# Five reorderings in a decoder layer: value tiles, last down products, turned copies, norm statistics, shift

## What was changed

The last sequence computes its four second-half value tiles in slots 7, 8, 9 and 10, one each. The last iteration's eight down products use four PSUM banks in turn. In iteration 5, ScalarE copies the turned tiles 4 and 5 before it casts hidden tiles 2 and 3. The layer-norm aggregates, reciprocal roots and normalised tiles go by halves of four tiles, and the first token difference waits for slot 46. In the slot in which a new group's shift is made, VectorE subtracts the shift for slot j + 2 first.

```diff
@@ -66,7 +66,7 @@
 def value_parts(s, n):
 
     if s == NS - 1:
-        return {7: (0,), 8: (1, 2), 9: (3,)}.get(n, ())
+        return (n - 7,) if 7 <= n < 11 else ()
     return (n - 4,) if 4 <= n < 8 else ()
 
 
@@ -1442,7 +1442,8 @@
     RESULT_AT = {CK * (g + 1) + 1 + t: ST * g + t for g in range(NS - 2) for t in range(ST)}
     RESULT_AT.update({CK * (NS - 1) + i: ST * (NS - 2) + t for t, i in enumerate((2, 4, 6, 9))})
     RESIDUAL_AT = {CK * (g + 1) - (7 if g < NS - 1 else 4) + t: ST * g + t for g in range(NS) for t in range(ST)}
-    TOKENS_AT = {45: 0, 50: 1, 54: 2, 58: 3}
+    NORMS_AT = {38: (0, 1), 40: (2, 3), 41: (4, 5), 42: (6,), 43: (7,)}
+    TOKENS_AT = {46: 0, 50: 1, 54: 2, 58: 3}
 
     def accs(j):
 
@@ -1567,8 +1568,8 @@
                 ffn.pool_weights(pool, 0, j - 32)
             if 38 <= j < 42:
                 ffn.pool_weights(pool, 1, j - 38)
-            if j == 39:
-                ffn.pool_roots(pool)
+            if j in (37, 40):
+                ffn.pool_roots(pool, (j - 37) // 3)
             if j in TOKENS_AT:
                 pool.wait_ge(sc_ready, NSL)
                 pool.wait_ge(block_done, j)
@@ -1769,12 +1770,13 @@
             if j in CN_AT and CN_AT[j] < LOADED:
                 dve_cn(dve, CN_AT[j])
             if i == CK - 4 and g + 1 < NS:
+                dve_sub(dve, j + 2)
                 dve_shift(dve, g + 1)
             if j and not i:
                 dve_inverse(dve, g - 1)
             if j + LEAD < NSL:
                 dve_maxima(dve, j + LEAD)
-            if j + 2 < NSL:
+            if j + 2 < NSL and (i != CK - 4 or g + 1 == NS):
                 dve_sub(dve, j + 2)
             if j - 1 in TURN_AT:
                 ffn.dve_turned(dve, TURN_AT[j - 1])
@@ -1791,9 +1793,8 @@
                 ffn.dve_weights(dve, 0, 2)
             if j in (36, 39):
                 ffn.dve_stats(dve, (j - 36) // 3)
-            if 40 <= j < 44:
-                ffn.dve_norm(dve, 2 * (j - 40))
-                ffn.dve_norm(dve, 2 * (j - 40) + 1)
+            for t in NORMS_AT.get(j, ()):
+                ffn.dve_norm(dve, t)
             if j in WEIGHTS_AT:
                 ffn.dve_weights(dve, 1, WEIGHTS_AT[j])
         for d in range(DK):
@@ -2108,9 +2109,12 @@
 
     def wait_bank(eng, key):
 
-        if use_ahead[key] is None:
-            return
-        kind, a, b, c = use_ahead[key]
+        if use_ahead[key] is not None:
+            wait_read(eng, use_ahead[key])
+
+    def wait_read(eng, key):
+
+        kind, a, b, c = key
         if kind == "x":
             eng.wait_ge(xt_lo, 2 * NPROD * a + 2 * b + c + 1)
         elif c:
@@ -2130,6 +2134,10 @@
             slot[:, 6].rearrange("p (k c) -> p k c", c=P)
 
     TILES = (4, 5, 6, 7, 0, 1, 2, 3)
+
+    def down_bank(it, n):
+
+        return work[:, 2 + n % 2 if it < NIT - 1 else n % 4, :]
 
     def hidden_order(it):
 
@@ -2197,11 +2205,10 @@
 
     PL = nc.gpsimd
 
-    def pool_roots(pool, s):
-        pool.wait_ge(ve_done, s + 1)
-        for h in range(2):
-            PL.tensor_tensor(rstd[:, ST * h:ST * h + ST], ve[:, ST * h:ST * h + ST], mhalf[:, 0:ST], ALU.pow)\
-                .then_inc(rstd_done, 1)
+    def pool_roots(pool, s, h):
+        pool.wait_ge(ve_done, 2 * s + h + 1)
+        PL.tensor_tensor(rstd[:, ST * h:ST * h + ST], ve[:, ST * h:ST * h + ST], mhalf[:, 0:ST], ALU.pow)\
+            .then_inc(rstd_done, 1)
 
     def pool_tokens(pool, s, n):
 
@@ -2253,7 +2260,8 @@
                 for i in range(4):
                     pool_weights(pool, 2 * it + 2, i)
             if it == HB - 3:
-                pool_roots(pool, 1)
+                for h in range(2):
+                    pool_roots(pool, 1, h)
             if it == HB - 2:
                 for n in range(4):
                     pool_tokens(pool, 1, n)
@@ -2360,12 +2368,11 @@
             act_hidden(act, it, 1)
             if before:
                 act_turned(act, 1, 3)
+                act_turned(act, 1, 4)
             act_hidden(act, it, 2)
             if before:
-                act_turned(act, 1, 4)
+                act_turned(act, 1, 5)
             act_hidden(act, it, 3)
-            if before:
-                act_turned(act, 1, 5)
 
 
     V = nc.vector
@@ -2377,16 +2384,16 @@
         V.memset(wait_pad[:, 4 + h:5 + h], 0.0)
         for t in range(ST * h, ST * h + ST):
             V.bn_stats(stats[:, t, :], xn[:, t, :]).then_inc(st_done, 1)
-        if h:
-            dve.wait_ge(st_done, TH * s + TH)
-            V.memset(wait_pad[:, 6:7], 0.0)
-            for t in range(TH):
-                V.bn_aggr(mv[:, t, :], stats[:, t, :]).then_inc(ag_done, 1)
-            dve.wait_ge(ag_done, TH * s + TH)
-            V.tensor_scalar(ve[:], mv[:, :, 1], LN_EPS, None, ALU.add).then_inc(ve_done, 1)
+        dve.wait_ge(st_done, TH * s + ST * h + ST)
+        V.memset(wait_pad[:, 6:7], 0.0)
+        half = slice(ST * h, ST * h + ST)
+        for t in range(ST * h, ST * h + ST):
+            V.bn_aggr(mv[:, t, :], stats[:, t, :]).then_inc(ag_done, 1)
+        dve.wait_ge(ag_done, TH * s + ST * h + ST)
+        V.tensor_scalar(ve[:, half], mv[:, half, 1], LN_EPS, None, ALU.add).then_inc(ve_done, 1)
 
     def dve_norm(dve, s, t):
-        dve.wait_ge(rstd_done, 2 * s + 2)
+        dve.wait_ge(rstd_done, 2 * s + t // ST + 1)
         V.tensor_scalar(xn[:, t, :], xn[:, t, :], mv[:, t, 0:1], rstd[:, t:t + 1], ALU.subtract, ALU.mult)\
             .then_inc(xn_done, 1)
 
@@ -2451,7 +2458,7 @@
             dve.wait_ge(xs_landed[t // ST], 16 * (it // HB) + 16)
         else:
             dve.wait_ge(acc_done, TH * (it - 1) + n + 1)
-        V.scalar_tensor_tensor(xs[:, t, :], work[:, 2 + n % 2, :], WSCALE, xs[:, t, :], ALU.mult, ALU.add)\
+        V.scalar_tensor_tensor(xs[:, t, :], down_bank(it, n), WSCALE, xs[:, t, :], ALU.mult, ALU.add)\
             .then_inc(acc_done, 1)
 
     def dve_rest(dve, inverse, results, results_stored):
@@ -2585,10 +2592,14 @@
         pe.wait_ge(wd_lo, it + 1)
         tiles = (0, 3) if t < ST else (2, 1)
         pe.wait_ge(hidl_done, 4 * it + max(hidden_order(it).index(q) for q in tiles) + 1)
-        if TH * it + n >= 2:
+        if it == NIT - 1 and n < 2:
+            wait_read(pe, last_in[n])
+        elif it == NIT - 1:
+            pe.wait_ge(acc_done, TH * it + n - 3)
+        elif TH * it + n >= 2:
             pe.wait_ge(acc_done, TH * it + n - 1)
         for f, q in enumerate(tiles):
-            last = three(PE, work[:, 2 + n % 2, :], hid[:, q, 0, c], hid[:, q, 1, c],
+            last = three(PE, down_bank(it, n), hid[:, q, 0, c], hid[:, q, 1, c],
                          wd_part(it, 0)[:, f, :], wd_part(it, 1)[:, f, :], f == 0, f == 1)
         end(("d", it, n), last)
...
```

More of the change, by code:

```diff
@@ L2652, in ffn_programs @@
     return FfnPrograms(sync_x=sync_x, sync_weights=sync_weights, sync_down=lambda sp: load_wd(sp, 0),
-                       sync_rest=sync_rest, pool_roots=lambda pool: pool_roots(pool, 0),
+                       sync_rest=sync_rest, pool_roots=lambda pool, h: pool_roots(pool, 0, h),
                        pool_tokens=lambda pool, n: pool_tokens(pool, 0, n), pool_weights=pool_weights,
```

## The computation

```python
x = x + attn(layernorm(x))            # 16 heads of 32, q and k normalised, window |i-j| <= 16 at even distances
x = x + cross(layernorm(x), ctx)      # softmax((z Wq + bq)(ctx Wk + bk)^T) (ctx Wv + bv), one head of width 512
n = layernorm(x)
x = x + (silu(n @ wg.T) * (n @ wu.T)) @ wd.T     # wg, wu, wd: int32 weights times 1/127, hidden width 1536
```

## Where the time went without the edit

| what | value |
|---|---|
| median of three runs | 1188.18 us (1187.63 to 1188.24) |
| the profiled execution's own time, and its span | 1186.96 us, 1184.8 us |
| TensorE (PE) matmul busy | 1154.3 us, 97% |
| VectorE (DVE) / ScalarE (ACT) / GpSimd (POOL) busy | 865.0 / 548.0 / 430.3 us |
| matmuls started in 718 to 720 us, granted clock | 11, 1.00 |
| matmuls started in 724 to 726, 726 to 728, 728 to 730 us, granted clock | 5, 6, 6, each at 0.50 |
| VectorE's 128x4 operation L1708 at 718.88 us, and the next 128x4 one (L1710) | 1.64 us, 0.16 us |
| GpSimd's first token difference (L2213) | 717.71 us, for 2.78 us |

### Its profile

One profiled execution on the slowest core, in us unless ns is written; L12 is line 12 of the kernel. 1 busy time (PEld: TensorE's weight loads), 2 busy tenths in 40 slices (PEclk: granted clock), 3 DMA queues, 4 the chain that ended last, 5 costly groups with the idle time before them and its releaser, 6 DMA issues.

```text
span 1184.8 us, 17278 instructions
## 1 busy us (share of the span) xinstructions
PE 1154.3 (97%) x6446; PEld 937.6 (79%) x6446; DVE 865.0 (73%) x1344; ACT 548.0 (46%) x862; POOL 430.3 (36%) x383
## 2 busy tenths in 40 slices
PE   8999999999989999999999998999999998999998
PEld 6777678777767888888888886878778887888886
DVE  6676675684684657876687697875899878888875
ACT  5355454455364445554455445544444445444431
POOL 1256665665752300200020041132445842444431
PEclk9899999999989999999999998999999999999999
DMA  8011020200134434333344445523311112511101
GB/s 298 4 29 44 10 63 1 81 37 19 54 108 128 174 119 158 107 107 126 117 149 161 160 160 182 164 81 125 125 54 54 54 54 72 169 50 51 52 19 72
DMA packets 55875, 112.27 MB, mean 95 GB/s; under 512 B 5105, under 2 KB 17393, under 8 KB 54769
## 3 DMA queue, kind: packets, MB, share of 16 engines
q1 hardware_dynamic: 55792, 111.17, 28.3%
HBM read 90.18 MB, written 20.97 MB: 94 GB/s over the span
## 4 chain that ended last, share of the span: by engine, by line
PE 81%; DVE 10%; ACT 3%; issue 3%; POOL 2%; DMA 0%; SPq 0%; ACTq 0%; DVEq 0%
PE work L192 15%; PE work L194 14%; PE work L193 14%; PE score L192 4%; PE score L193 4%; PE score L194 4%; PE score L2575 4%; PE score L2577 4%; PE score L2576 4%; PE score L1173 2%; PE work L2575 2%; PE work L2577 2%; PE work L2576 2%; PE score L1187 1%; PE score L1191 1%
## 5 line engine op out<-in xcount | busy, mean ns | idle before, releaser
L511 POOL TENSOR_TENSOR probs<-probs,band 128x544 f32<-128x544 f32 (+1 forms) x64 | 92.4, 1444 | 85.9 <-ACT probs L642 85.6
L2248 POOL TENSOR_TENSOR hid<-fg,hid 128x512 fp32r<-128x512 f32 x48 | 84.4, 1778 | 106.5 <-ACT hid L2315 106.5
L192 PE MATMUL score<-pt_h,cn_h 128*128 128x512 f32 x256 | 102.1, 399 | 3.0 <-DVE pt_l L1721 3.0
L193 PE MATMUL score<-pt_l,cn_h 128*128 128x512 f32 x256 | 100.9, 394 | 0.0
L192 PE MATMUL work<-x_q_h,ct_h 128*128 128x512 f32 x256 | 100.2, 392 | 0.0
L194 PE MATMUL work<-x_q_h,ct_l 128*128 128x512 f32 x256 | 99.7, 390 | 0.0
L193 PE MATMUL work<-x_q_l,ct_h 128*128 128x512 f32 x256 | 99.7, 389 | 0.0
L2454 DVE SCALAR_TENSOR_TENSOR fx<-work,fx 128x512 f32<-128x512 f32 x96 | 65.7, 685 | 40.3 <-PE work L194 40.2
L192 PE MATMUL work<-wqkv_h,xt_h 128*128 128x512 f32 (+1 forms) x256 | 93.7, 366 | 0.9 <-DVE wqkv_l L850 0.9
L2575 PE MATMUL score<-fxt,w_hl 128*128 128x512 f32 x236 | 92.3, 391 | 1.5 <-DVE fxt L2402 0.8
L1558 POOL TENSOR_TENSOR xr<-xr,bv_row 128x512 f32<-128x512 f32 x16 | 27.9, 1768 | 180.9 <-DMA xr<-x_scratch 180.9
(11 more groups left out here) (258 smaller groups left out, 3184.2 us busy)
## 6 DMA issues: line engine op xcount, KB each, us to landing
ct_raw<-in_ctx_t SPq DMA_DIRECT2D x32, 512.0 KB, 4.7
cn_raw<-in_ctx_n SPq DMA_DIRECT2D x32, 512.0 KB, 4.0
w_stage<-in_wg_t SPq DMA_DIRECT2D x12, 512.0 KB, 3.7
w_stage<-in_wu_t SPq DMA_DIRECT2D x12, 512.0 KB, 3.7
wd_raw<-in_wd_t SPq DMA_DIRECT2D x12, 512.0 KB, 3.8
x_in<-in_x SPq DMA_DIRECT2D x16, 256.0 KB, 2.7
xs<-in_x SPq DMA_DIRECT2D x4, 1024.0 KB, 5.4
x_scratch<-xs SPq DMA_DIRECT2D x4, 1024.0 KB, 4.7
```

The lines of the kernel that those rows point to most:

```text
L192: pe.matmul(out, hi_s, hi_m, start=first, stop=False)
L193: pe.matmul(out, hi_s, lo_m, start=False, stop=False)
L511: PL.tensor_tensor(probs[:, n % 2, :, 0:w], probs[:, n % 2, :, 0:w], band[:, c0:c0 + w].unsqueeze(1).to_broadcast([P, HPG, w]), ALU.mult). ...
L2248: PL.tensor_tensor(hid[:, q, 1, :], g[:, q, :], hid[:, q, 0, :].bitcast(F32), ALU.subtract).then_inc(hidl_done, 1)
```

## On the chip

New time over old: 0.9978, so close to no change.

The change took 1182.86 us, median of 18 runs (1180.42 to 1185.34). In the same 18 rounds the kernel before took 1184.95 us (1182.89 to 1188.24); the 1188.18 us that the prediction started from was the median of its first three. The ratio is 0.9978, 95% interval 0.9970 to 0.9987: by it 2.6 us of 1185 are gained (the two medians differ by 2.1 us).

The account below looks back on a forecast made before the run. The prediction took TensorE, busy 97% of the span, to bound the kernel. Its terms, 2.8 + 2.2 + 1.0 + 0.6 = 6.6 us, gave 1181.6 us, range 1178.4 to 1186.0.

Parts of the forecast that it names:

- TensorE is the limit, only its waits count: Whole kernel: TensorE is busy 97% of the span, so the change wins only where TensorE waits or runs slowly.
- Turned copies ahead of two casts: Middle of the feed-forward part: TensorE waits 2.1 us for turned tiles; copying them before two 0.62 us casts wins 1.0 us.
- Slots 43 to 46: Three TensorE waits there, 3.8 us in all; about 1.0 us expected to stay, 2.8 us won.
- strongest way to slower: Token difference slows VectorE in slots 46 and 47, clock still falls, value tile lengthens self-attention's drain some 3 us: 1191 us.
- The clock behind slot 46: 14 matmuls at granted clock 0.50 take 6.1 us against 3.2; without the waits, 2.9 us at three chances in four: 2.2 us.
- Four banks at the end: TensorE's 1.25 us bank wait becomes a wait for GpSimd's second low part, about 1169.9 instead of 1170.49: 0.6 us.
- Value tiles of the last sequence spread over four slots: The value tiles were counted as nothing in the forecast sum.

## Looking back

### Why the prediction was right in direction and too large in size

The main cause of the measured 2.6 us is the order of ScalarE's copies in iteration 5. With that order changed alone the kernel took 1181.95 us against 1184.77 (ratio 0.9975), and the stage behind it became 2.46 us shorter. The whole change gained no more (ratio 0.9978). The other four reorderings together are worth nothing: up to slot 46 they win 0.9 us, in iteration 2 of the feed-forward part they lose 0.8 us, and the rest is flat. The forecast of 1181.6 us (1178.4 to 1186.0), faster, held the measured 1182.86; but it meant a gain of 6.6 us, from a start of 1188.18 us that lay 3.2 us above the median of 18 runs of the kernel before. That it came so near is in part luck: taken off the median of 1184.95 us, the same sum gives 1178.4 us, 4.5 us too low.

- **"TensorE is the limit, only its waits count": right.** Against a second profile of the kernel before, in which the clock did not fall behind slot 46, the stages of the change differ by -0.94 (cross-attention slots 28 to 48), +0.79 (the feed-forward part up to iteration 5) and -2.45 us (from there on): -2.6 us, which is what the 18 runs measured. The two profiled spans themselves differ by 1.2 us only, because that execution of the change was already 1.4 us later at 257 us, before anything that was changed.
- **Turned copies ahead of two casts, forecast 1.0 us, measured 2.46 us: right mechanism, mis-sized.** The sum went by the length of two casts, 0.62 us each. But the casts stood first in ScalarE's order and themselves waited for VectorE's products. ScalarE's timeline of the kernel before:

```profile
986.41 0.62 ACT L2315 CAST hid<-fg 128x512 fp32r<-128x512 f32 x1 [1.47 <-DVE fg L2439]
986.93 1.06 ACT L2292 CAST fxt<-score 128x512 fp32r<-128x512 f32 x2
...
990.19 0.62 ACT L2315 CAST hid<-fg 128x512 fp32r<-128x512 f32 x1 [2.19 <-DVE fg L2439]
990.71 1.06 ACT L2292 CAST fxt<-work 128x512 fp32r<-128x512 f32 x2
```

  The copies (L2292) inherited idle times of 1.47 and 2.19 us besides the casts, and TensorE's products waited for what is made from them:

```profile
988.38 0.47 PE L2575 MATMUL score<-fxt,w_hl 128*128 128x512 f32 x1 [0.84 <-DVE fxt L2402]
...
992.16 0.47 PE L2575 MATMUL work<-fxt,w_hl 128*128 128x512 f32 x1 [1.28 <-DVE fxt L2402]
```

  Once the copies go first, both waits vanish whole. They are worth more than their 2.12 us, because a matmul row is 0.39 us long while matmuls that do not wait start 0.23 us apart: from start to start the first wait held TensorE for 1.23 us (987.15 to 988.38) instead of 0.23.
- **Slots 43 to 46, forecast 2.8 us, measured 0.9 us: the step that failed.** Of TensorE's three waits there, 3.8 us, it allowed 1.0 us to stay, "part of it from the token difference in its new slot"; its own strongest way to slower had VectorE slowed in slots 46 and 47 by that difference. VectorE's subtraction for slot 46 did come early and its shift did become short, but the moved GpSimd operation of 2.68 us fell exactly on VectorE's low part of slot 46, which took 2.83 us instead of 0.69, and TensorE waited 2.28 us for it. With the first two token differences in slots 50 and 52 that wait was gone and the kernel took 1180.33 us. So the term was right as far as the order on VectorE goes; moving GpSimd's operation by a single slot spent most of it. Some 0.5 us more were lost earlier, between slots 28 and 44: the wait of 1.28 us in front of the last maxima is gone from the list, but the stretch from the third group's maxima to them became only 0.76 us shorter (98.21 to 98.97). A part of that is a new pause, too short to be listed as a wait: the product at 704.66 us starts 0.48 us after the one before it instead of 0.23 us. Its cause stays open.
- **The clock behind slot 46, forecast 2.2 us: not shown.** The forecast read one execution as the rule. Behind its waits in slots 43 to 46 TensorE ran at half its clock in the first profile of the kernel before. The granted clock was 0.50 there in two of three profiles with the old order of these slots, with the same waits in all three, and in none of three with a new order. Whether the new order makes the fall rarer, three profiles against three do not show. Two falls, near 54 and near 350 us, stand in all six profiles. But the executions have other falls, which come and go too, in code that the change leaves alone: the first profile of the kernel before had one at 122 to 126 us that the second had not, and a kernel with only the reorderings of statistics, token differences and shift had one at 80 to 86 us that no other profile has. That kernel, which took 1185.13 us over 12 runs, gained nothing (ratio 1.000, at best 0.999). How often the clock fell behind slot 46 in the runs without a profile stays open; a gain of 2 us from it is not in the times.
- **Four banks at the end, forecast 0.6 us, measured none.** TensorE starts its last down products 3.5 us after GpSimd starts on the low parts, before and after, and waits 1.25 us in both. The forecast had TensorE wait for the second of four low parts, and took for two of them half of the row of four, 2.96 us of 5.92. But the four are not equally long: in the kernel before, the first two took 1.75 and 1.72 us and ended at 1170.39 us, the last two took about 1.3 us each. VectorE's addition that frees the bank ended at 1170.46 us, and TensorE started at 1170.49. The bank and the second low part came free within 0.1 us of each other, so removing one of two equal waits gave nothing.
- **Statistics by half, not priced at all: 0.8 us lost.** The helper that was split serves iteration 2 as well, where TensorE waits for VectorE: its stretch of statistics went from 5.65 to 6.46 us and TensorE's wait from 0.63 to 1.43 us.
- **Value tiles of the last sequence spread over four slots, counted as nothing: right.** From the last stall before them, at 257 us, to the product that ends the stage's last wait, at 349.4 us, the two kernels take 92.27 and 92.22 us.

### What to carry to other kernels

When an engine's instruction waits for another engine, everything behind it in program order inherits that wait: put work that is ready ahead of work that is not, and price the move by the wait that it ends on the limiting engine (here 2.1 us, measured 2.46), not by the blocker's length (here 1.2 us): the idle time in front of the blocker counts too. When a GpSimd operation on SBUF is moved, look at which VectorE operation with two SBUF inputs it will lie on next, and put it where TensorE has other work (here the slots with the 12 result matmuls, where a low part of 2.78 us cost TensorE no wait). Before a gain is claimed from a fall of the clock in one profile, profile the same kernel a second time.

### What the runs showed of the hardware that was not expected

A VectorE operation with two SBUF inputs does not merely slow down beside a GpSimd operation that started before it, it seems to wait for its end: in the kernel after, the low part began at 719.90 us, GpSimd's difference ended at 722.18 us (719.50 + 2.68), and the low part ended at 722.73 us, 0.55 us later, for an operation of 0.69 us. In the kernel before, the 128x4 operation of 1.64 us ended at 720.52 us, GpSimd's at 720.49 us (717.71 + 2.78). In the same stretch a maximum taken from PSUM (718.16 us, 0.68 us) ran at its usual length. The epsilon addition of the kernel after, 128x4 with one SBUF input, was held too: it ended at 873.72 us (873.09 + 0.63, alone 0.17 us), GpSimd's weight sum at 873.70 us. The Trainium skill, "SBUF — State Buffer", section "SBUF: two separate sides", says that the port pair that VectorE and GpSimd share is an exclusive lock: whichever starts first holds it for the whole instruction, and of VectorE's operations those in a two-port mode take it, and those with two SBUF inputs against a GpSimd operation that reads SBUF. The low part (0.55 us behind GpSimd's end), the 128x4 operation (0.03 us) and the maximum from PSUM (not held) agree; whether the epsilon addition ran in a two-port mode no run shows.

Executions of one kernel differ by up to 5.5 us, and the longer ones show the lower mean granted clock: of 21 runs of the kernel before (1182.92 to 1188.39 us), the ten with a mean clock of 0.993 have a median of 1184.04 us, and the two with 0.988 took 1187.62 and 1188.39 us. In its two profiles the waits of slots 43 to 46 repeat to 0.01 us; their spans differ by 4.1 us, 2.9 of them in the slots where the clock fell in one profile only, and about 1.5 us at 122 to 126 us, where it fell in the same profile only.
